# The third filter of hop 3 applied to whole chunks, with the transpose sent over DRAM

**Profiler page.** How to read it: one execution, slowest core, us unless ns; L and a number is a source line. 1 busy time by engine, 2 the same in 40 slices (tenths; PEclk the granted TensorE clock), 3 DMA queues, 4 the chain that set the end, 5 groups by cost and what they waited for, 6 DMA issues and landing times.

```text
span 251.7 us, 3740 instructions
## 1 busy us (share of the span) xinstructions
PE 244.9 (97%) x1136; PEld 203.0 (81%) x1136; DVE 203.2 (81%) x395; ACT 192.8 (77%) x335; POOL 16.0 (6%) x23
## 2 busy tenths in 40 slices
PE   8999999999999999999999999999999999999991
PEld 8688888888888888886888888888888888888871
DVE  0998889896789889897888979767676767798865
ACT  2999899886868787978878787777777777779850
POOL 1000000000003021130000000000000000011322
PEclk9999999999999999999999999999999999999999
DMA  6999999930000000000043210000000000301002
GB/s 219 384 390 383 386 386 387 392 133 0 0 3 3 0 0 3 0 0 1 19 105 48 59 25 3 0 0 1 4 0 0 0 0 3 83 1 42 21 24 83
DMA packets 20276, 22.59 MB, mean 90 GB/s; under 512 B 9760, under 2 KB 10656, under 8 KB 20128
## 3 DMA queue, kind: packets, MB, share of 16 engines
q1 hardware_dynamic: 19968, 22.03, 25.5%
q10 hardware_dynamic: 288, 0.33, 0.4%
HBM read 20.25 MB, written 2.10 MB: 89 GB/s over the span
## 4 chain that ended last, share of the span: by engine, by line
PE 84%; DVE 5%; ACT 3%; issue 3%; DMA 2%; SPq 1%; POOL 1%; POOLq 0%; DVEq 0%; ACTq 0%
PE filters L436 18%; PE filters L429 18%; PE filters L430 18%; PE pair L429 9%; PE pair L436 9%; PE pair L430 9%; PE weighted L404 3%; ACT ring_high L572 3%; DVE ring_low L697 2%; DMA adj<-a_t 2%; PE turned L406 1%; DVE stats L613 1%; SPq L293 1%; ACT nodes L533 1%; DVE operand_low L653 0%
## 5 line engine op out<-in xcount | busy, mean ns | idle before, releaser
L697 DVE TENSOR_TENSOR ring_low<-adj,ring_high 128x512 fp32r<-128x512 f32 x240 | 160.1, 687 | 31.4 <-ACT ring_high L572 28.7
L572 ACT ACTIVATE ring_high<-adj 128x512 fp32r<-128x512 f32 x240 | 148.7, 629 | 30.0 <-PE filters L430 14.2
L429 PE MATMUL filters<-ring_high,operand_low 128*128 128x512 f32 x156 | 61.8, 396 | 0.0
L436 PE MATMUL filters<-ring_low,operand_high 128*128 128x512 f32 x156 | 61.0, 391 | 0.2 <-DVE ring_low L697 0.2
L430 PE MATMUL filters<-ring_high,operand_high 128*128 128x512 f32 x156 | 60.8, 389 | 0.0
L436 PEld LDWEIGHTS filters<-ring_low,operand_high 128*128 128x128 f32 x156 | 29.3, 188 | 7.1 <-DVE ring_low L697 0.9
L430 PEld LDWEIGHTS filters<-ring_high,operand_high 128*128 128x128 f32 x156 | 29.3, 188 | 5.7
L429 PEld LDWEIGHTS filters<-ring_high,operand_low 128*128 128x128 f32 x156 | 29.3, 188 | 5.6
L429 PE MATMUL pair<-ring_high,operand_low 128*128 128x512 f32 x84 | 33.3, 396 | 0.0
L436 PE MATMUL pair<-ring_low,operand_high 128*128 128x512 f32 x84 | 32.9, 392 | 0.2 <-DVE ring_low L697 0.2
L430 PE MATMUL pair<-ring_high,operand_high 128*128 128x512 f32 x84 | 32.7, 390 | 0.0
(11 more groups left out here) (86 smaller groups left out, 207.0 us busy)
## 6 DMA issues: line engine op xcount, KB each, us to landing
adj<-a_t SPq DMA_DIRECT2D x48, 256.0 KB, 9.6
resident_raw<-a_t SPq DMA_DIRECT2D x16, 256.0 KB, 9.7
nodes<-x_rows SPq DMA_DIRECT2D x1, 1024.0 KB, 11.8
scratch<-turned_blocks SPq DMA_DIRECT2D x4, 256.0 KB, 2.0
turned_rows<-scratch SPq DMA_DIRECT2D x16, 64.0 KB, 2.5
lead<-lead_in SPq DMA_DIRECT2D x3, 256.0 KB, 4.0
out_rows<-nodes SPq DMA_DIRECT2D x3, 256.0 KB, 2.4
lead<-lead_in ACTq DMA_DIRECT2D x1, 192.0 KB, 2.9
```

The costliest lines, as they stand in the source:

```text
L429: nc.tensor.matmul(bank, y_low, a_high, start=first, stop=False)
L436: used = nc.tensor.matmul(bank, y_high, a_low, start=False, stop=last)
L572: nc.scalar.activation(ring_high[:, n % RING, :], source, ACT.Copy).then_inc(high_ready, 1)
L697: nc.vector.tensor_tensor(ring_low[:, n % RING, :], source, ring_high[:, n % RING, :].bitcast(F32), ALU.subtract).then_inc(low_ready, 1)
```

**Old kernel.**

| what | value |
|---|---|
| time, median of 3 | 254.26 us (253.55 to 254.32) |
| the profiled execution's own time | 253.49 us |
| span of its profile | 251.7 us, granted TensorE clock 0.998 |
| PE busy | 244.9 us (97%) |
| DVE busy | 203.2 us (81%) |
| ACT busy | 192.8 us (77%) |
| TensorE's waits that the trace names, whole span | 0.2 us and 0.2 us for the low half of a ring item, 1.1 us at the start |
| VectorE's wait for ScalarE's high halves, 160 to 216 us | 13.9 us in 18 waits |
| ScalarE's wait for hop 3's weighted chunks, 160 to 216 us | 4.7 us in 4 waits |

**Task.**

```python
h = relu(adj @ (x @ W1) + b1)
h = relu(adj @ (h @ W2) + b2)
x = layernorm(x + h)
A2 = adj @ adj
A3 = A2 @ adj
f1 = adj @ x @ V1          # V1, V2, V3: W1, W2, W3 of the second layer
f2 = A2 @ x @ V2
f3 = A3 @ x @ V3
out = layernorm(x + (f1 + f2 + f3) / 3.0)
```

**Change tried.** For chunks 0 to 2 of hop 3 the wide step also multiplies the chunk, split into high and low, by a split V3 into `weighted`, with three fp32r matmuls of 512 columns. ScalarE then copies `weighted` instead of the sum into `chunk_t`, one step behind the wide step, and the turn goes over DRAM by blocks as for hop 2. The eight fp32 matmuls of these three chunks are gone; chunk 3 keeps them. V3 joins the lifts that are split once. The visits of hop 4's chunks 0 and 1 come one step earlier.

```diff
--- before.py
+++ after.py
@@ -22,6 +22,9 @@
 WIDE = TILES
 LIFTS = {2: 0, 3: 1}
 
+THIRD = 2
+THIRD_WIDE = range(3)
+
 
 X_GROUPS = ((0, 4), (4, 8), (8, 12), (12, 16))
 X_SPLIT = (0, 0, 1, 3)
@@ -44,8 +47,8 @@
 
 BLOCK = 32
 STRIPS = P // BLOCK
-BY_BLOCKS = {(2, 0): 17, (2, 1): 18, (2, 2): 16, (4, 0): 15}
-POSTS_AFTER = {(4, 1): 10, (4, 2): 5, **BY_BLOCKS}
+BY_BLOCKS = {(2, 0): 17, (2, 1): 18, (2, 2): 16, (3, 0): 20, (3, 1): 20, (3, 2): 19, (4, 0): 14}
+POSTS_AFTER = {(4, 1): 9, **BY_BLOCKS}
 
 
 def streamed(k):
@@ -111,9 +114,21 @@
 LIFT_STEP = (1, 2, 0)
 
 
+def evacuation_step(hop, c):
+
+    if hop == 3 and c in THIRD_WIDE:
+        return STEPS.index((hop, c, WIDE)) + 1
+    return end_of(hop, c)
+
+
+def item_of(hop, c):
+
+    return BEFORE[STEPS.index((hop, c, WIDE))]
+
+
 def evacuations(n):
     return [(hop, c) for hop in range(HOPS) for c in range(CHUNKS)
-            if (hop, c) != (HOPS - 1, CHUNKS - 1) and BEFORE[end_of(hop, c)] + RING == n]
+            if (hop, c) != (HOPS - 1, CHUNKS - 1) and BEFORE[evacuation_step(hop, c)] + RING == n]
 
 
 def norm_plan(hop, c):
@@ -168,9 +183,9 @@
         nodes = sb("nodes", [P, TILES, D])
         chunk_t = sb("chunk_t", [P, CHUNK])
         par = sb("par", [P, PARAMS])
-        lift_high = sb("lift_high", [P, len(LIFTS), D], F32R)
-        lift_raw = nc.alloc_sbuf_tensor_at("lift_raw", [P, len(LIFTS), D], F32, offset=place[0])
-        lift_low = sb("lift_low", [P, len(LIFTS), D], F32R)
+        lift_high = sb("lift_high", [P, THIRD + 1, D], F32R)
+        lift_raw = nc.alloc_sbuf_tensor_at("lift_raw", [P, THIRD + 1, D], F32, offset=place[0])
+        lift_low = sb("lift_low", [P, THIRD + 1, D], F32R)
         ident = sb("ident", [P, P])
         stats = sb("stats", [P, TPC, 6])
         moments = sb("moments", [P, TPC, 2])
@@ -326,6 +341,9 @@
             load_rows(2, 1)
             store_blocks(2, 2)
             load_rows(2, 2)
+            for c in THIRD_WIDE:
+                store_blocks(3, c)
+                load_rows(3, c)
             store_blocks(4, 0)
             load_rows(4, 0)
             for c in range(CHUNKS - 1):
@@ -379,7 +397,7 @@
             def bank_free(hop, c):
                 if hop == 0 and c == 0:
                     pe.wait_ge(operand_low_ready, len(X_GROUPS))
-                elif hop in (0, 3) and c > 0:
+                elif hop == 0 and c > 0:
                     pe.wait_ge(operand_low_ready, operands(hop, c - 1))
                 elif hop == 1 and c > 0:
                     pe.wait_ge(residual_added, residuals(hop, c - 1))
@@ -428,6 +446,9 @@
                         pe.wait_ge(resident_high_ready, residents(c, k))
                 nc.tensor.matmul(bank, y_low, a_high, start=first, stop=False)
                 used = nc.tensor.matmul(bank, y_high, a_high, start=False, stop=False)
+                if hop == 3 and k == WIDE and c in THIRD_WIDE:
+                    third_filter(bank, c, n)
+                    return
                 if i < STREAMED:
                     used.then_inc(high_used, 1)
                     pe.wait_ge(low_ready, n + 1)
@@ -439,6 +460,20 @@
                 if k == TILES - 1:
 
                     used.then_inc(chunk_summed, 1)
+
+            def third_filter(bank, c, n):
+
+                z_high, z_low = ring_high[:, n % RING, :], ring_low[:, n % RING, :]
+                product = weighted[:].rearrange("p t d -> p (t d)")
+                if c:
+                    pe.wait_ge(chunk_evacuated, 3 * CHUNKS + c)
+                nc.tensor.matmul(product, lift_low[:, THIRD, :], z_high, start=True, stop=False)
+                nc.tensor.matmul(product, lift_high[:, THIRD, :], z_high, start=False, stop=False
+                                 ).then_inc(high_used, 1)
+                pe.wait_ge(low_ready, n + 1)
+                nc.tensor.matmul(bank, lift_high[:, LIFTS[3], :], z_low, start=False, stop=False)
+
+                nc.tensor.matmul(product, lift_high[:, THIRD, :], z_low, start=False, stop=True).then_inc(low_used, 1)
 
             def warm():
 
@@ -487,7 +522,12 @@
         @block.scalar
         def _(act):
             def evacuate(hop, c):
-                act.wait_ge(chunk_summed, hop * CHUNKS + c + 1)
+                source = sums_of(hop, c)
+                if hop == 3 and c in THIRD_WIDE:
+                    act.wait_ge(low_used, item_of(hop, c) + 1)
+                    source = weighted[:].rearrange("p t d -> p (t d)")
+                else:
+                    act.wait_ge(chunk_summed, hop * CHUNKS + c + 1)
 
                 before = (hop, c - 1) if c else (hop - 1, CHUNKS - 1)
                 if before in BY_BLOCKS:
@@ -501,7 +541,7 @@
                     nc.scalar.activation(chunk_t[:], sums_of(hop, c), ACT.Relu, bias=par[:, b:b + 1]
                                          ).then_inc(chunk_evacuated, 1)
                 elif hop < 4:
-                    nc.scalar.activation(chunk_t[:], sums_of(hop, c), ACT.Copy).then_inc(chunk_evacuated, 1)
+                    nc.scalar.activation(chunk_t[:], source, ACT.Copy).then_inc(chunk_evacuated, 1)
                 else:
                     nc.scalar.activation(chunk_t[:], sums_of(hop, c), ACT.Copy, scale=1.0 / 3.0
                                          ).then_inc(chunk_evacuated, 1)
@@ -643,7 +683,7 @@
                 dve.wait_ge(operand_high_ready, operands(hop, c))
                 high, low = operand_high[:, (hop + 1) % 2, part, :], operand_low[:, (hop + 1) % 2, part, :]
                 source = {1: nodes[:, part, :], 2: turned[:]}.get(hop, weighted[:])
-                if hop == 2 and (hop, c) in BY_BLOCKS:
+                if (hop, c) in BY_BLOCKS:
                     source = turned_rows[:, (hop + 1) % 2, part, :]
                 nc.vector.tensor_tensor(low, source, high.bitcast(F32), ALU.subtract).then_inc(operand_low_ready, 1)
 
@@ -732,7 +772,7 @@
         "x_rows": x.reshape(TILES, P, D).transpose(1, 0, 2),
         "params": np.concatenate([np.asarray(L0_gnn_W2), np.asarray(L0_gnn_b1)[:, None],
                                   np.asarray(L0_gnn_b2)[:, None], np.asarray(L1_gnn_W3)], axis=1),
-        "lifts": np.stack([np.asarray(L1_gnn_W1), np.asarray(L1_gnn_W2)], axis=1),
+        "lifts": np.stack([np.asarray(L1_gnn_W1), np.asarray(L1_gnn_W2), np.asarray(L1_gnn_W3)], axis=1),
     }
     arrays = {name: np.ascontiguousarray(a) for name, a in arrays.items()}
     nc = bacc.Bacc("TRN2", target_bir_lowering=False, num_devices=1, dynamic_dma_scratch_size=1024)
```

**After the run.** Change in run time: -0.24%.

The kernel after takes 253.26 us (median of 20 runs, 252.71 to 253.75), the kernel before 253.84 us in the same comparison (20 runs, 253.30 to 254.32). The ratio is 0.9976 with a 95% interval of 0.9969 to 0.9984, a gain of 0.4 to 0.8 us. The profiled execution took 253.34 us, its span is 251.5 us, and TensorE's granted clock is 1.0 throughout.

A forecast was written before the change was run, and what follows sets the result against it. TensorE was taken to bound the kernel: 0.89 us of fp32 matmuls became 3 x 0.23 = 0.68 us, 0.21 us a chunk, 0.63 us for three, so 254.26 - 0.63 = 253.6 us, range 252.9 to 254.5.

The forecast's parts named there:

- The forecast time, 253.6 us: Whole kernel: likeliest time after the change, 254.26 - 0.63 = 253.6 us; chance of within 0.3% was 0.54.
- TensorE bounds the kernel here: Hops 3 and 4: the chain that ended last is nothing but TensorE's matmuls, one every 0.23 us.
- The size, 0.21 us a chunk: Hop 3's chunks 0 to 2: 0.89 us of fp32 matmuls replaced by 0.68 us of fp32r, 0.63 us for three.
- VectorE's three more transposes of 0.70 us fit: VectorE, 160 to 216 us: 13.9 us idle waiting for ScalarE's copies leaves room for the three transposes.
- The way over DRAM stays hidden: Hop 3's chunks 0 to 2: ScalarE's wait for rows from DRAM is covered by its ring, four items ahead.
- 0.2 to 0.8 was allowed for: ScalarE at hop 3's rows: may wait 0.2 to 0.8 us, as steps give 9.5 or 8.9 us.
- The 9.7 us foreseen: DRAM way, read from hop 4's chunk 0: rows there about 9.7 us after the copy began.
- the ring's four items: ScalarE's ring in hop 3: four items ahead, worth some 3.6 us of TensorE's work.
- The prediction's slower side, 255.7 us: Hop 3: rows 2 us or more late empty the ring, TensorE loses about 0.7 us a chunk; slower's chance 0.11.
- Hop 4's visits change no work: Hop 4: moving its visits by a step changes no work; no gain was counted for it.

**Why the prediction was right.**

The main cause of the gain is TensorE's shorter product. In each of three chunks eight fp32 matmuls of 128 columns, 0.89 us in the chain of work that ended last, gave way to three fp32r matmuls of 512 columns at 0.23 us each. Between the wide products of two neighbouring chunks the trace after has 189.91 - 177.63 = 12.28 us, where the trace before had 188.50 - 176.00 = 12.50 us between two old products: 0.22 us a chunk. Three of them are 0.66 us, and the time fell by 0.58 us, ratio 0.9976 (0.9969 to 0.9984). Chain before, then after (start, length, what):

```profile
188.50 0.89 PE weighted L404 x8
...
177.63 0.23 PE weighted L470
...
189.91 0.23 PE weighted L470
```

The whole stretch that the change touches shows the same. From TensorE's first matmul with a split weight in hop 2 (`lift_low`) to its first matmul behind hop 4's last sum (lines 477 and 512), the kernel before took 244.24 - 128.06 = 116.18 us and the kernel after 244.30 - 128.76 = 115.54 us, 0.64 us less. With hop 4's visits alone moved it stayed at 116.22 us, and with the visits put back in the kernel after at 115.57 us. Where this stretch begins differs from one profile to another by up to 0.86 us, whatever the kernel, so the spans of two single profiles, 251.7 and 251.5 us here, do not show the gain. Timeline before, then after:

```profile
128.06 0.39 PE L429 MATMUL filters<-ring_high,lift_low 128*128 128x512 f32 x1
...
244.24 0.60 PE L477 MATMUL weighted<-nodes,ident 128*128 128x256 f32 x2
...
128.76 0.39 PE L447 MATMUL filters<-ring_high,lift_low 128*128 128x512 f32 x1
...
244.30 0.59 PE L512 MATMUL weighted<-nodes,ident 128*128 128x256 f32 x2
```

The forecast time, 253.6 us, was about 0.4 us too high for a reason outside the mechanism: it starts from the median of three runs, 254.26 us, where twenty runs of the same kernel gave 253.84 us.

- **TensorE bounds the kernel here, so a matmul's length is paid in full: shown.** With the old product issued twice in three chunks the kernel took 256.61 us against 253.95, 2.66 us more where 3 x 0.89 = 2.67 was expected. With the new one's three matmuls doubled it took 255.31 us, 1.36 us over before where 1.46 was expected. Nothing of either length lies in slack.
- **The size, 0.21 us a chunk: right.** It was the difference of two durations on the same chain, 0.89 and 3 x 0.23, and needed no guess about overlap. The Trainium skill, page "TensorE: Matmul & The Clock Gate", section "Back-to-back issue gap", gives two spacings for 512 columns, about 216 ns by its formula for an isolated matmul and about 131 ns sustained; the trace after, at a granted clock of 1.0, shows 0.23 us from matmul to matmul in the wide step and its neighbours, near the first and far from the second.
- **VectorE's three more transposes of 0.70 us fit: right.** VectorE rose from 203.2 to 205.5 us of busy time, and from 160 to 205 us, the stretch they stand in, the trace has no wait of TensorE for it.
- **The way over DRAM stays hidden: right, though not by the sum as it stood.** ScalarE waited 0.2 us once, where 0.2 to 0.8 was allowed for. The 9.7 us foreseen from ScalarE's copy to the rows counts the last load's issue, 0.6 us, on top of its landing, but the landing is counted from the issue's start (with the rows met three steps earlier, chunk 0's last load was issued at 173.09 us, took 2.59 us to land, and ScalarE went on at 175.70); without it the rows that it was read from give 217.4 + 2.5 - 210.8 = 9.1 us. Chunk 2's rows were met 200.10 - 190.96 = 9.1 us after the copy without a wait. Chunk 1 took 188.69 - 178.67 = 10.0 us, because one of its four issues took 1.43 us. That this lies near 9.7 is chance. That the visits' place matters is shown: with ScalarE and VectorE sent to the rows three steps earlier, so that ScalarE stood there for 2.0, 2.8 and 1.7 us, the kernel took 254.68 us against 253.95, ratio 1.0030 (1.0016 to 1.0045). The prediction took the ring's four items for some 3.6 us of cover, which is more than this run shows: where ScalarE put nothing into the ring for 2.5 us TensorE lost nothing, where it was 3.1 and 3.3 us TensorE lost 0.3 and 0.8 us. The prediction's slower side, 255.7 us for rows 2 us late with 0.7 us lost in each of three chunks, was too dear: here TensorE lost 1.1 us over the three. The store of 256 KB lands after 2.0 us and a load of 64 KB after 2.5 us. The Trainium skill, page "DMA: Bandwidth & Descriptors", section "Anatomy of one DMA — SWDGE (gpsimd) path", fits a transfer on GpSimd's path as about 2.0 us plus its bytes over 436 GB/s. These transfers were issued by SyncE, for which that section gives no fit, and an estimate by it, 2.6 us for the store and 2.2 us for a load, has the two the wrong way round.
- **Hop 4's visits change no work: true, but they shorten a wait at the end.** The prediction overlooked that chunk 2's visit moves too. It also took the chain that ended last for nothing but TensorE's matmuls to the end of hop 4; in the kernel before, from 232.16 to 245.21 us, that chain runs over ScalarE, VectorE and GpSimd instead, for the ring and the normalisation. There ScalarE's normalisation of chunk 2 held up its last two copies. With the three visits alone moved, the copies start 0.20 us behind TensorE's last sums instead of 0.55 us, TensorE comes to them 0.31 us sooner, and the kernel took 253.77 us against 253.93, ratio 0.9993 (0.9983 to 1.0003), which is a small gain or none. With the visits put back in the kernel after, the ratio to before was 0.9980 (0.9969 to 0.9991). So the visits are not the main cause. Beside the new product the profile has 0.20 us for them: TensorE comes to the copies 245.07 - 244.30 = 0.77 us after its last sums, with the visits put back 0.97 us as in the kernel before. The times do not resolve so little. The 0.64 us of the product and these 0.20 us make 0.84 us, a little over the 0.4 to 0.8 us that the times allow; whether something takes the rest back is not shown.

**What to carry to other kernels.**

Where the chain that ended last is an unbroken row of matmuls, price a change of them by their spacing in that chain on both sides, and take the difference: both doublings here came within about 0.1 us of such a sum. A transfer that replaces TensorE's work is free only as long as the visit that waits for it stands far enough behind; read the time from the copy's start to the landing, and set it against the steps in between. For a late visit, look at all the time in which the engine feeds nothing to the next one: here that, and not the wait alone, put the three chunks in the order of their losses. Read every entry of a table of places that a diff replaces, defaults included: the one that dropped out was the one whose move showed at the end.

**What the runs showed of the hardware that had not been expected.**

The four loads of a chunk do not always go out at the same pace: the four issues took 2.6 us for chunks 0 and 2 of hop 3 and 3.4 us for chunk 1 of the kernel after, with one issue of 1.43 us where the median is 0.64. It was chunk 1 in every kernel that sends hop 3's chunks over DRAM: 3.35 us with hop 4's visits put back, 2.73 us with the new product doubled, 2.95 us with the rows met earlier, and 2.59 or 2.60 us for chunks 0 and 2 in all three. Queue timeline of the kernel after (start, length, issue):

```profile
170.95 2.61 SPq L336 DMA_DIRECT2D turned_rows<-scratch  x4
...
183.26 3.40 SPq L336 DMA_DIRECT2D turned_rows<-scratch  x4
...
195.54 2.61 SPq L336 DMA_DIRECT2D turned_rows<-scratch  x4
```

It is that chunk whose rows ScalarE had to wait for in the kernel after. What held the issue up, the runs do not show.
